# A gated cross-attention and expert layer on one core: the output projection's seven steps in another order, with the loads, stores and rests around them moved

**Profiler page.** The page is one execution under the profiler, slowest core; times in us unless marked ns, Lnnn a source line. Parts: engine busy times, 40 slices in busy tenths (PEclk is TensorE's granted clock), DMA queues, the critical chain, the costliest instruction groups (busy, mean ns, idle before and its releaser), DMA issues.

```text
span 932.1 us, 13368 instructions
## 1 busy us (share of the span) xinstructions
PE 844.2 (91%) x4298; PEld 706.0 (76%) x4298; DVE 539.6 (58%) x1316; ACT 460.8 (49%) x1109; POOL 449.8 (48%) x325
## 2 busy tenths in 40 slices
PE   9994969999999999999999997988798979779897
PEld 7773848888888888888789876767686767657786
DVE  6866445544343586563845665656666656535664
ACT  4643335455354474544636665555565645523232
POOL 0383243644624536244325655556565655632365
PEclk9997979999999999999999997999999989889999
DMA  6553949696364454959796974666675656632001
GB/s 225 181 168 116 345 169 356 242 340 212 122 213 152 160 190 153 364 211 342 286 303 227 321 224 153 230 212 223 222 247 203 239 190 231 228 110 85 23 35 57
DMA packets 108357, 193.70 MB, mean 208 GB/s; under 512 B 8705, under 2 KB 51841, under 8 KB 108289
## 3 DMA queue, kind: packets, MB, share of 16 engines
q1 hardware_dynamic: 108288, 192.86, 59.6%
HBM read 118.38 MB, written 74.45 MB: 207 GB/s over the span
## 4 chain that ended last, share of the span: by engine, by line
PE 60%; DVE 10%; ACT 8%; issue 7%; DMA 6%; POOL 5%; SPq 4%; ACTq 0%; DVEq 0%; POOLq 0%
PE chain L1649 8%; PE chain L1650 7%; PE chain L1651 7%; PE extra L1649 5%; PE extra L1651 5%; PE extra L1650 5%; ACT probs L962 4%; PE extra L1877 3%; PE extra L1883 3%; PE extra L1880 3%; PE chain L1833 2%; PE chain L1798 2%; DMA x_ring<-in_x 2%; DVE probs L1376 2%; POOL full_bias L714 2%
## 5 line engine op out<-in xcount | busy, mean ns | idle before, releaser
L686 POOL TENSOR_TENSOR w_lo<-w_raw,w_hi 128x1024 fp32r<-128x1024 f32 x33 | 83.5, 2531 | 197.0 <-ACT w_hi L830 196.9
L962 ACT ACTIVATE probs<-probs,neg_max 128x128 f32<-128x128 f32 x256 | 99.5, 390 | 45.4 <-DVE neg_max L1376 45.2
L1877 PE MATMUL extra<-forms,w_ring 128*128 128x512 f32 x168 | 78.1, 465 | 43.6 <-issue 18.7
L722 POOL TENSOR_TENSOR probs<-probs,prob_scale 128x512 f32<-128x512 f32 x64 | 66.6, 1041 | 100.6 <-DVE prob_scale L1387 99.3
L714 POOL TENSOR_TENSOR full_bias<-mask_bias,pos_bias 128x1024 f32<-128x1024 f32 x32 | 76.0, 2375 | 65.1 <-DVE neg_max L1376 51.0
L1649 PE MATMUL chain<-t_hi,w_hi 128*128 128x512 f32 x256 | 100.1, 391 | 1.9 <-ACT kept_u L862 1.9
L1651 PE MATMUL chain<-t_hi,w_lo 128*128 128x512 f32 x256 | 99.6, 389 | 0.0
L1650 PE MATMUL chain<-t_lo,w_hi 128*128 128x512 f32 x256 | 99.6, 389 | 0.0
L830 ACT ACTIVATE w_hi<-w_raw 128x1024 fp32r<-128x1024 f32 x59 | 62.5, 1061 | 65.3 <-PE extra L1651 29.3
L1833 PEld LDWEIGHTS chain<-probsT,v 128*128 128x128 f32 x512 | 67.8, 198 | 11.7 <-issue 8.3
L1877 PEld LDWEIGHTS extra<-forms,w_ring 128*128 128x128 f32 x168 | 34.1, 203 | 55.9 <-issue 36.2
(11 more groups left out here) (221 smaller groups left out, 2057.2 us busy)
## 6 DMA issues: line engine op xcount, KB each, us to landing
w_ring<-wo_scr SPq DMA_DIRECT2D x42, 512.0 KB, 6.2
kT<-k_scr SPq DMA_DIRECT2D x32, 512.0 KB, 3.7
qT<-q_scr SPq DMA_DIRECT2D x32, 512.0 KB, 4.6
v<-v_scr SPq DMA_DIRECT2D x32, 512.0 KB, 6.3
wo_scr<-t_sum SPq DMA_DIRECT2D x28, 512.0 KB, 5.0
v_scr<-dve_out SPq DMA_DIRECT2D x48, 256.0 KB, 5.4
k_scr<-dve_out SPq DMA_DIRECT2D x48, 256.0 KB, 2.8
q_scr<-dve_out SPq DMA_DIRECT2D x48, 256.0 KB, 5.3
```

Of the source, the lines that this page charges most:

```text
L686: pool.tensor_tensor(w_lo[i][:, :], w_from[i][:, :], w_hi[i][:, :].bitcast(F32), ALU.subtract).then_inc(w_lo_made[i], 1)
L962: ins = act.activation(probs[p][:, b, :], probs[p][:, b, :], ACT.Exp, bias=neg_max[:, p, b:b + 1], scale=-1.0, accum_out=sums[:, p, b:b + 1])
L1877: pe.matmul(bank, wh, th, start=fresh, stop=False, skip_group_check=True)
```

**Timings so far.**

| | before |
|---|---|
| time, median of 3 runs | 942.67 us (942.53 to 944.7) |
| the profiled execution's own time | 933.91 us |
| its span | 932.1 us |
| PE busy, share of the span | 844.2 us, 91% |
| DVE, ACT, POOL busy | 539.6, 460.8, 449.8 us |
| PE busy from 70 to 135 us (groups 1 and 2) | 17.85 of 30.00 and 25.69 of 35.00 us, clock 0.77 and 0.88 |
| PE busy from 170 to 460 us (most of the other groups) | 287.86 of 290.00 us, clock 1.00 |
| PE busy from 560 to 840 us (heads with seven-step projections) | 232.78 of 280.00 us, clock 0.93 |

**Task.**

```python
# x: (8, 128, 512), ctx: (8, 128, 512), 32 heads of 128
h   = layernorm(x)
q   = rmsnorm(h) @ w_q.T ;  k = ctx @ w_k.T ;  v = ctx @ w_v.T
p   = softmax(q @ k.T + position_bias, masked)        # per batch and head
x   = x + tanh(g_xattn) * (h + (p @ v) @ w_out.T)
y   = layernorm(x)
# 8 experts of rank 16, the top 2 per token, weights normalised
x   = x + tanh(g_ffn) * (y @ W_base.T + b_base + sum_e route_e * (y @ A_e.T) @ B_e.T)
```

**Change tried.** The steps of the seven-step output projection are taken as P2, P5, P3, P1, P6, P7, P4. POOL makes the rests of the sum forms ahead of adding the position bias (`add_bias`), and P6's behind `scale_probs`. The loads of step weights go to the front of a head's list on SP and into four ring places; the two buffers of the standard heads' w_o forms give way to two of the 16 form places. In the groups, w_o's halves are loaded in two lots, in group 1 ahead of the next group's weights together with three of the four x tiles; its forms P6, P7, P4 and P3 are made and stored one stage later, in four output places in place of three. VectorE makes the next group's P5 rest ahead of w_o's sums. One semaphore counts ACT's reads of attended blocks where there were two.

```diff
-OUT_ORDER = (S_P1, S_P6, S_P7, S_P4, S_P2, S_P5, S_P3)
+OUT_ORDER = (S_P2, S_P5, S_P3, S_P1, S_P6, S_P7, S_P4)
...
-W_RING = 3
+WO_PLACES = (14, 15)
+W_RING = 4
+W_OUT_PLACES = 4
...
 def form_table():
 
     place, free = {}, {}
-    freed_at = {k: done_with(0) if k < 4 else 0 for k in range(FORM_PLACES)}
+
+    freed_at = {k: done_with(0) if k < 4 else done_with(1) if k in WO_PLACES else 0 for k in range(FORM_PLACES)}
     for n in BY_SEVEN:
+        spare = WO_PLACES if n == BY_SEVEN[-1] else ()
         for pair in range(PAIRS):
             for steps in ((S_P1, S_P5), (S_P2, S_P3, S_P6, S_P4, S_P7)):
                 for i in steps:
-                    k = min(freed_at, key=lambda j: (freed_at[j], j))
+                    k = min(set(freed_at) - set(spare), key=lambda j: (freed_at[j], j))
                     place[n, pair, i], free[n, pair, i] = k, freed_at[k]
                     freed_at[k] = COUNT["unit", n, 2 * OUT_ORDER.index(i) + 1] + 1
-    return place, free
-
-
-FORM_AT, FORM_FREE = form_table()
+    return place, free, max(freed_at[k] for k in WO_PLACES)
+
+
+FORM_AT, FORM_FREE, WO_FREE = form_table()
...
+        wo_out = [t_raw[3], t_sum[0], t_sum[1], t_raw[1]]
+
+        def out_at(m, i):
+
+            return (3, m) if i == S_P3 else (i % 3, 2 * m + i // 3)
...
+                return forms[:, WO_PLACES[j], 0:D], forms[:, WO_PLACES[j], D:2 * D]
...
-            def load_wo(m):
+            def load_wo(m, r):
 
                 if m in (0, 3):
                     for i in range(STEPS):
                         sp.wait_ge(t_lo_made[i], (0 if i == S_P1 else 1) + m // 3)
+                    sp.wait_ge(first_t_lo, 2)
                 else:
                     sp.wait_ge(form_lo_made, STEPS * m)
+                    if r == 1:
+                        sp.wait_ge(wo_stored[3], 16 * m)
                 first_head = FIRST_BY_SEVEN + 2 * PAIRS * m
-                if m == 0:
-                    sp.wait_ge(first_t_lo, 2)
-                for r in range(2):
-                    for c in range(2):
-                        src = w_o[first_head + c:first_head + c + 2 * PAIRS - 1:2, :, r * D // 2:(r + 1) * D // 2]
-                        sp.dma_start(wo_block[2 * r + c].rearrange("p (q n) -> p q n", q=PAIRS),
-                                     src.rearrange("q p n -> p q n")).then_inc(wo_loaded, 16)
+                for c in range(2):
+                    src = w_o[first_head + c:first_head + c + 2 * PAIRS - 1:2, :, r * D // 2:(r + 1) * D // 2]
+                    sp.dma_start(wo_block[2 * r + c].rearrange("p (q n) -> p q n", q=PAIRS),
+                                 src.rearrange("q p n -> p q n")).then_inc(wo_loaded, 16)
 
             def store_wo(m, steps):
                 for i in steps:
-                    n = STEPS * m + i
-                    sp.wait_ge(form_lo_made, n + 1)
-                    sp.dma_start(wo_scr[m, i, :, :, :], wo_out[n % W_RING][:, :, :]).then_inc(
-                        wo_stored[n % W_RING], 16)
+                    k, _ = out_at(m, i)
+                    sp.wait_ge(form_lo_made, STEPS * m + i + 1)
+                    sp.dma_start(wo_scr[m, i, :, :, :], wo_out[k][:, :, :]).then_inc(wo_stored[k], 16)
...
+                if g == 1:
+                    load_wo(0, 0)
+                    load_wo(0, 1)
+                if g in (1, 2):
+                    for n in range(4 * (g - 1), 4 * g - 1):
+                        load_x_tile(n)
                 if 0 < g < GROUPS - 1:
                     reload_w(g + 1, A22)
                     reload_w(g + 1, A12)
                 if g - 1 in W_TURNS:
-                    store_wo(W_TURNS[g - 1], (S_P3,))
-                if g in W_TURNS:
-                    load_wo(W_TURNS[g])
+                    store_wo(W_TURNS[g - 1], (S_P6, S_P7, S_P4, S_P3))
+                if g > 1 and g in W_TURNS:
+                    load_wo(W_TURNS[g], 0)
                 for places in parts(g):
                     for t in places:
                         store_c11(g, t)
                     if g in (1, 2):
-                        for n in range(4 * (g - 1), 4 * g):
-                            load_x_tile(n)
+                        load_x_tile(4 * g - 1)
+                    if g > 1 and g in W_TURNS:
+                        load_wo(W_TURNS[g], 1)
...
-                    if g in W_TURNS:
-                        store_wo(W_TURNS[g], (S_P6, S_P7, S_P4))
...
+                if h + 1 < H:
+                    for n, i in weights_first_used(h + 1):
+                        load_form(n, i)
...
                 second = summed and of_pair(h - 1)[3]
-                if second:
-                    sum_lo(h - 1, S_P6)
                 for n in pieces_of(h):
                     piece_lo(n)
                 ahead = h + 2 < H and h > 0
                 if ahead:
                     scale_probs(h + 2, 0)
-                    if h + 3 < H:
-                        add_bias(h + 3)
                 if second:
-                    sum_lo(h - 1, S_P4)
-                    sum_lo(h - 1, S_P7)
+                    for i in SUM_STEPS[1:]:
+                        sum_lo(h - 1, i)
                 elif summed:
                     sum_lo(h - 1, S_P5)
                 if ahead:
+                    if h + 3 < H:
+                        add_bias(h + 3)
                     scale_probs(h + 2, 1)
...
             def wo_hi(m, steps):
 
                 for i in steps:
-                    n = STEPS * m + i
                     if i in (S_P1, S_P2, S_P4):
                         act.wait_ge(wo_loaded, 64 * (m + 1))
                     else:
                         act.wait_ge(form_summed, 4 * m + (S_P5, S_P6, S_P7, S_P3).index(i) + 1)
-                    if n >= W_RING:
-                        act.wait_ge(wo_stored[n % W_RING], 16 * (n // W_RING))
-                    act.activation(wo_out[n % W_RING][:, 0, :].bitcast(F32R), wo_from[i], ACT.Copy).then_inc(
-                        form_hi_made, 1)
+                    if i == S_P3:
+
+                        act.wait_ge(form_lo_made, STEPS * m + i)
+                    k, uses = out_at(m, i)
+                    if uses > 0:
+                        act.wait_ge(wo_stored[k], 16 * uses)
+                    act.activation(wo_out[k][:, 0, :].bitcast(F32R), wo_from[i], ACT.Copy).then_inc(form_hi_made, 1)
...
+                    if t == 1 and g - 1 in W_TURNS:
+                        wo_hi(W_TURNS[g - 1], (S_P3,))
...
                 next_hi(g, S_P6)
                 next_hi(g, S_P7)
-                if g in W_TURNS:
-                    wo_hi(W_TURNS[g], (S_P6, S_P7, S_P4))
                 for t in range(PLACES):
                     make_c21(g, t)
                 next_hi(g, S_P4)
                 if g in W_TURNS:
-                    wo_hi(W_TURNS[g], (S_P3,))
+                    wo_hi(W_TURNS[g], (S_P6, S_P7, S_P4))
...
                 if g - 1 in W_TURNS:
-                    wo_lo(W_TURNS[g - 1], (S_P3,))
+                    wo_lo(W_TURNS[g - 1], (S_P6, S_P7, S_P4, S_P3))
...
                 next_lo(g, S_P2)
+                if g == X_FIRST - 1:
+                    for i in (1, 2):
+                        dve.wait_ge(wo_stored[i], 16 * 6)
+                    for k in range(3):
+                        token_sum(1, k)
+                    sum_last_token(1)
+                next_lo(g, S_P5)
                 if g in W_TURNS:
                     for k in range(3):
                         wo_sum(W_TURNS[g], k)
                     wo_lo(W_TURNS[g], (S_P1, S_P2))
                     wo_sum(W_TURNS[g], 3)
                     wo_lo(W_TURNS[g], (S_P5,))
-                if g == X_FIRST - 1:
-                    for i in (1, 2):
-                        dve.wait_ge(wo_stored[i], 16 * STEPS)
-                    for k in range(3):
-                        token_sum(1, k)
-                    sum_last_token(1)
-                next_lo(g, S_P5)
                 for t in range(PLACES):
                     make_c22(g, t)
                 next_lo(g, S_P6)
                 next_lo(g, S_P7)
-                if g in W_TURNS:
-                    wo_lo(W_TURNS[g], (S_P6, S_P7, S_P4))
...
-                dve.wait_ge(block_hi_made, of_block(count, i))
+                dve.wait_ge(blocks_read, of_block_hi(count, {S_P1: B11, S_P2: B21, S_P3: B22}[i]))
```

More of the change, by code:

```diff
@@ L90, in of_block, with of_block_hi @@
     return len(BLOCK_STEPS) * count + BLOCK_STEPS.index(i) + 1
+def of_block_hi(count, k):
+    return 4 * count + k + 1
 def of_sum(count, i):
@@ L213, in program @@
             w_ring = [s2(f"w_ring{i}", [P, 2, BANK]) for i in range(W_RING)]
-            wo_std = [s2(f"wo_std{j}", [P, 2, BANK], F32R) for j in range(2)]
+            s2("room2", [P, P * 8])
             kept_b12, kept_s1 = s2("kept_b12", [P, BANK]), s2("kept_s1", [P, BANK])
@@ L269, in program @@
             sem(n) for n in ("wo_loaded", "form_summed", "form_hi_made", "form_lo_made"))
-        wo_stored = [sem(f"wo_stored{i}") for i in range(W_RING)]
```

(66 more changed lines are left out.)

**Estimate beforehand.** TensorE was taken to set the pace nearly everywhere, with gains where it idles: 19 + 3 - 3 for the groups plus 17 for the heads is 36 us, so 942.67 becomes about 907 us, between 890 and 930.

**Effect.** Run time went down by 6.0%.

| | before | after |
|---|---|---|
| time, median of 4 runs | 942.60 us (938.01 to 944.70) | 885.70 us (884.32 to 887.60) |
| ratio to before | | 0.9404, 95% interval 0.9365 to 0.9443 |
| the profiled execution's own time | 933.91 us | 885.28 us |
| its span | 932.1 us | 883.4 us |
| granted clock, mean | 0.965 | 0.992 |

The kernel is 56.9 us faster by the medians and 48.7 us by the two profiled spans; before's profiled execution was quicker than all four of its runs here. The traces can share out only the 48.7.

What follows compares the result with a forecast made beforehand.

Steps and rivals of the forecast that it cites:

- the groups: TensorE's stalls in groups 1 and 2: 19 of 22.8 us removed, 3 us more for half-clock matmuls, 3 us charged.
- the heads: Seven-step projections: TensorE's waits of 34.1 us go with the new step order and sooner weights; half counted, 17 us.
- The charge for the second lot: Groups 2, 3, 9 and 10: w_o's loads start later, behind P3's rest; 3 us charged against the gain.
- three kinds of TensorE's waits: In the heads: 18.7 us without visible releaser, 7.9 us for POOL's rests, 7.5 us for step weights; together 34.1 us.
- which will catch up with TensorE, so I take half: Heads: a VectorE, ScalarE and POOL loop through the scores limits the gain, so 17 of 34.1 us is counted.
- the case for no gain: w_o's second lot costs 8 us in four groups, later bias 2 us in 12 pairs; near 945 us; within 0.3%: 0.03.
- the waits without a visible releaser: Six waits at a unit's first matmul in the heads, 18.7 us, laid to P6 needing a sum only just being made.

**Why the prediction was right in direction and short in size.**

I forecast 907 us (890 to 930) and 92% for faster; measured were 885.7 us. The stretches were right, groups 1 and 2 and the heads with seven-step projections. One term of the sum, the groups, came out smaller than forecast, and one, the heads, was halved that should not have been; the two errors partly cancel.

The groups. I took off 19 of 22.8 us of TensorE's stalls, added 3 for matmuls at the lower clock and charged 3 for the later second lot of loads of w_o, the output projection's weights: 19 us in all. The stretch up to the first attended head became 13.9 us shorter, with the two stalls at 11.2 us and TensorE's busy time down by 1.4 us (478.00 to 476.61). The mechanism was the one named: with SyncE's old order of loads in groups 1 and 2 put back alone, the stalls were 23.0 us again and 10.0 us of the time came back. What I missed is that the fourth x tile stays behind the next group's weights and four stores, and the statistics, w_o's sums and ScalarE still wait for it. The charge for the second lot did not come due: from 170 to 460 us TensorE is busy for 289.04 of 290.00 us.

The heads, the term that was mis-sized. I summed three kinds of TensorE's waits to 34.1 us and took half, 17 us, since a loop of VectorE, ScalarE and POOL through the scores would catch up. The heads became 34.8 us shorter in the two traces (7.4 ahead of the first unit, a chain of six matmuls of which a step has two, 27.3 from the first to the last unit, the end unchanged). The step that failed is "which will catch up with TensorE, so I take half". Such a loop is there: with the early loads alone put into the kernel before, a turn of four heads takes 44.4 us in place of 46.5, ScalarE still waits 32.1 us to keep a pair's block B12 behind P7's rest (the low part of P7's split operand, made by POOL), and TensorE stands for the blocks. But the change cuts that loop too: with the rests ahead of the bias those waits of ScalarE fall from 30.6 to 6.8 us, and a turn from 46.5 to 42.2 us. I had the bias only as a cost, in the case for no gain. Nor did I count that TensorE gets its higher clock back where it no longer waits: in the stretch of the units its 1366 matmuls take 9.3 us less at a granted clock of 1.00 against 0.94. That the undivided 34.1 us comes so near to 34.8 is in part luck: by the cut stretches of the heads TensorE's idle time fell by 23.6 us, and its busy time by 11.4.

The main cause of the measured outcome is that in every turn of four heads the change takes away together three delays of which each hides the others: step weights asked for behind the k and q loads; P7's units early in the turn, ahead of a rest that is only just being made; and the rests behind the bias, which hold ScalarE, VectorE and, behind them, TensorE's next head. With all three gone the heads are 34.8 us shorter, of 48.7 us in all; the other 13.9 us are the groups'. From the changed kernel, putting back the late loads alone cost 21.4 us (23.9 with the smaller ring), the old order of steps alone 16.3 us, the old order on POOL alone 14.4 us. Together that is some 52 us, more than the 34.8 us that the heads gained. And in the kernel before, the early loads alone brought the ratio to only 0.9962 (0.9924 to 1.0000), 9.0 us by the medians: TensorE then stood 19.8 us for POOL's rests and 11.5 us more for the blocks behind them. The 16.3 us needs care: with the old order of steps put back alone, TensorE stands at P6 (19.2 us in six waits), because the change also moved P6's rest behind `scale_probs`; before, P6 did not wait for POOL. So that run shows that the new order on POOL needs the new order of steps, and not what the order of steps is worth by itself.

I also read the waits without a visible releaser wrongly. I put the six of them, 18.7 us, to the sums, since the second step, P6, would need one that was only just being made. Counted from the first unit of each turn, none of the six stands at P6: five stand at P5, the sixth step, and one at P1. They were step weights still in flight. From the trace of before, one such wait at P5, and one at P7, the third step:

```profile
696.08 0.90 SPq L525 DMA_DIRECT2D w_ring<-wo_scr  x2
...
702.71 0.47 PE L1877 MATMUL extra<-forms,w_ring 128*128 128x512 f32 x1 [3.40 <-issue]
...
726.02 1.26 POOL L746 TENSOR_TENSOR forms<-kept_b,forms 128x512 fp32r<-128x512 f32 x1
...
727.43 0.47 PE L1877 MATMUL extra<-forms,w_ring 128*128 128x512 f32 x1 [1.69 <-DMA w_ring<-wo_scr]
```

The weights asked for at 696.08 to 696.98 take 6.2 us to land by the median, and TensorE starts at 702.71. With nothing but the loads put ahead in the kernel before, all six waits are gone. The rests did hold TensorE, but at P7. Its six waits, one in each turn, were put down to the weights (7.5 us in four) and to POOL (7.9 us in two), because both come at nearly the same time: in the rows P7's rest ends at 727.28, and TensorE starts at 727.43 with the weights named. With the loads mended alone the same six waits are all for the rest, 19.8 us.

Still open: the 8.2 us between the difference of the medians (56.9) and that of the two spans (48.7) are runs of before that took longer than the one profiled, which no trace here shows; with a gain of 48.7 us the time would have been about 894 us, inside my range. The parts of the groups' change other than the order of loads (the forms one stage later, the fourth output place, the P5 rest ahead of w_o's sums) were not run alone; the traces leave about 1.6 of the 13.9 us for them. In the heads, the fourth ring place with early loads, the w_o forms moved into two form places and the single count of ScalarE's reads were not run alone either, nor were the two new orders put into the kernel before without the rest.

**What to carry to other kernels.**

When several delays share one turn of a loop, each can hide the others: mending one shows only a part of what it costs (here 0.4% by the ratio, 9.0 us by the medians, against 21.4 us when it alone is put back). The sum of the visible waits can be had only by a change that takes away all of them and the loop behind them. A wait without a named releaser is worth setting beside the landing time of the loads that its engine needs. For a queue that issues in program order, ask of each entry what the entries ahead of it wait for; a load that could start at once belongs ahead of one that must wait for an engine. In an engine's list, put what others wait for (here three rests of 1.3 us) ahead of what nobody needs yet (a bias of 2.4 us).

**What the runs showed that was not expected.**

Put into the kernel before, the early loads alone do not make its quickest run quicker (923.30 us, against 920.84 without them), but the longest takes 928.04 us against 943.45. The three kernels with the weights' loads at the end of the list spread by 22.6 us (before, 13 runs), 16.4 and 11.3 us (4 runs each); the five with the loads ahead by 0.8 to 4.7 us, the kernel before with that one edit among them (4.7 us in 10 runs). That the late loads' landing makes this spread is an inference from which kernels show it; no trace here compares two executions of one kernel.
